# Five steps behind the scores instead of eight, and attention and experts in one block

### Which function is being tuned?

```python
def layernorm(x): m = mean(x); v = var(x); return (x - m) / sqrt(v + 1e-5)

# cross-attention: 16 heads of 8 channels, 64 batches, 128 tokens, 77 context rows
q, k, v = layernorm(x) @ Wq, ctx @ Wk, ctx @ Wv          # split in heads
attn = softmax(where(mask, q @ k.T * 8 ** -0.5, -max))
x = x + tanh(g_xattn) * ((attn @ v) @ Wo)

# experts: 8 of them, two for each token
y = layernorm(x)
scores, idx = top_k(softmax(y @ Wg), 2)
scores = scores / (scores.sum(-1) + 1e-8)
expert_e(y) = (silu(y @ W11[e]) * (y @ W12[e])) @ W2[e]  # 128 -> 256 -> 128
x = x + tanh(g_ffn) * sum_k scores[k] * expert_idx[k](y)
```

### What was edited?

The lags behind the scores are shortened, so that the last step is NB + 4. Some operations move within the step, some waits now ask for the same step's signal. The second block is gone: its engine programs are functions called at the end of the programs of the first block, over its PSUM tensors. The 16 signals of the table and the landed scatters are waited for by name. The gate weights (`gates`) are computed after the last tile instead of before the first.

```diff
-        dest = sb("dest", [P, 2, TOPK], U32)
+        dest = sb("dest", [P, UNROLL, TOPK], U32)
-        attend = Plan(NB, UNROLL, FIRST, LOOP0, NB - 2 * UNROLL, NB + 7)
+        attend = Plan(NB, UNROLL, FIRST, LOOP0, NB - 2 * UNROLL, NB + 4)
...
-            xt_done: (3, -4), xt_copied: (3, -4), pv_done: (-1,), wo_done: (-2, -6), rden_done: (-2,), onorm_done: (-2,),
-            x1_done: (-3,), wo_taken: (4, -7), bn1_done: (4,), bn2_done: (-3,), mv_done: (4, -3), var_done: (4, -3), shift_done: (4, -3),
-            rstd_done: (4, -3), xn1_done: (3,), xn2_done: (-4,), pay_done: (-5,), max8_done: (-6,), ix8_done: (-6,),
-            m8_kept: (-6,), pick_done: (-6,), row8_done: (-7,), prow_done: (-7,), next_done: (-7,), dest_done: (-8,),
-            tok_done: (-8,), high_done: (2,), qh_done: (1,), low_done: (2,), kh_done: (2,), kl_done: (1,), vbd_done: (1,),
+            xt_done: (3, -3), xt_copied: (3, -3), pv_done: (-1,), wo_done: (-2, -4), rden_done: (-2,), onorm_done: (-2,),
+            x1_done: (-3,), wo_taken: (4, -5), bn1_done: (4,), bn2_done: (-3,), mv_done: (4, -3), var_done: (4, -3), shift_done: (4, -3),
+            rstd_done: (4, -3), xn1_done: (3,), xn2_done: (-3,), pay_done: (-4,), max8_done: (-4,), ix8_done: (-4,),
+            m8_kept: (-4,), pick_done: (-4,), row8_done: (-5,), prow_done: (-5,), next_done: (-5,), dest_done: (-5,),
+            tok_done: (-5,), high_done: (2,), qh_done: (1,), low_done: (2,), kh_done: (2,), kl_done: (1,), vbd_done: (1,),
...
+            ps_x = (ps_c, ps_t)
+            ps_h = ps_s
+            ps_y = (ps_ao, ps_bw)
...
+            def experts_sync(sp):
...
+                for r in range(UNROLL):
+                    sp.wait_ge(scat[r], NB // UNROLL * TOPK * 16)
+                sp.wait_ge(s_tab, TAB_TILES)
+                run(sp, experts, step, turn=lambda j, looped: load_table(mybir.EngineType.SP, row_of, 1, 5, j, looped))
...
+            def experts_tensor(pe):
+                pe.wait_ge(s_wffn, (2 + E) * 16)
+                pe.wait_ge(s_tab, TAB_TILES)
...
+            def experts_vector(dve):
...
+                dve.wait_ge(s_wffn, (2 + E) * 16)
+                run(dve, experts, step)
+                gates()
...
             def _(pool):
...
+                    if s.has(-5):
+                        k = s.par(-5)
+                        need(pool, s, wo_taken)
+                        need(pool, s, next_done, -1)
+                        pool.tensor_tensor(out=row8[:, k, :], in0=lrt[:, s.par(0), 1, :], in1=nextrow[:, :], op=ALU.add).then_inc(row8_done, 1)
+                        need(pool, s, row8_done)
+                        pool.tensor_tensor(out=prow[:, k, :, :], in0=pick[:, k, :, :],
+                                           in1=row8[:, k, :].unsqueeze(1).to_broadcast([P, TOPK, E]), op=ALU.mult).then_inc(prow_done, 1)
                     if s.has(1):
...
-                    if s.has(-8):
-                        need(pool, s, pay_done, -3)
+                    if s.has(-5):
+                        need(pool, s, pay_done, -1)
...
                         need(pool, s, dest_done)
                         need(pool, s, tok_done)
...
             def _(act):
...
                         act.activation(probT[:, 512:1024], ps_bw[:, :], ACT.Copy).then_inc(pb_copied, 1)
+                    if s.has(-3):
+                        need(act, s, shift_done)
+                        need(act, s, xt_done, -2)
+                        need(act, s, pay_done, -1)
+                        k = s.slot(0)
+                        act.activation(xn2[:, s.par(-3), :], rows(x_all, s, -3), ACT.Identity, bias=shift[:, k, 1:2],
+                                       scale=rstd[:, k, 1:2]).then_inc(xn2_done, 1)
...
-                        if s.looped or s.has(-9):
-                            act.wait_ge(scat[s.slot(-9)], (s.turn(-9) + 1) * (TOPK * 16))
+                        if s.looped or s.has(-8):
+                            act.wait_ge(scat[s.slot(-8)], (s.turn(-8) + 1) * (TOPK * 16))
...
             def _(pe):
...
+                    if s.has(-1):
+                        need(pe, s, pa_copied)
+                        need(pe, s, vbd_done, -2)
+                        for c in range(NC_A):
+                            ...
+                    if s.has(3) or s.has(-3):
                         need(pe, s, vkq_copied)
                         need(pe, s, xt_copied, -1)
                         if s.has(3):
                             need(pe, s, xn1_done)
                             last = pe.transpose(ps_t[:, 0:P], xn1[:, s.par(3), :], ident[:, :])
...
                     if s.has(-1):
-                        need(pe, s, pa_copied)
...
                         need(pe, s, pc_copied)
...
-                        need(pe, s, xt_copied, -1)
                         need(pe, s, wo_taken)
...
-                        if s.has(-5):
-                            last = pe.matmul(ps_bw[:, D:D + E], xt[:, 1 - s.par(0), P:2 * P], wg_s[:, :], start=True, stop=True)
-                        if s.has(-6):
+                        if s.has(-3):
+                            need(pe, s, xt_copied)
+                            last = pe.matmul(ps_bw[:, D:D + E], xt[:, s.par(0), P:2 * P], wg_s[:, :], start=True, stop=True)
+                        if s.has(-4):
                             need(pe, s, pick_done)
...
             def _(dve):
...
-                    if s.has(-8):
-                        need(dve, s, prow_done, -1)
-                        if s.looped or s.has(-10):
-                            dve.wait_ge(scat[s.slot(-10)], (s.turn(-10) + 1) * (TOPK * 16))
...
+                    if s.has(-5):
+                        need(dve, s, prow_done)
+                        if s.looped or s.has(-9):
+                            dve.wait_ge(scat[s.slot(-9)], (s.turn(-9) + 1) * (TOPK * 16))
```

More of the change, by code:

```diff
@@ L340, in flamingo_block, with load_experts @@
             ps_t = pb("ps_t", [P, 512])
+            ps_x = (ps_c, ps_t)
+            ps_h = ps_s
+            ps_y = (ps_ao, ps_bw)
+            def load_experts(engine, values, which, lag, j, looped):
+                per_turn = experts.unroll // PER
+                shift = (AHEAD + lag - 4 * (1 - which)) // PER
+                first, last = per_turn * j + shift, per_turn * (j + 1) + shift
+                if not looped:
+                    first, last = max(first, 0), min(last, NWORDS)
+                values.clear()
+                if looped or last > first:
+                    some = words[0:1, which, bass.ds(first, per_turn)] if looped else words[0:1, which, first:last]
+                    _, loaded = nc.values_load_multi_w_load_instructions(
+                        some, engines=[engine], min_val=0, max_val=(1 << (EBITS * PER)) - 1,
+                        skip_runtime_bounds_check_because="eight numbers of three bits")
+                    skipped = 0 if looped else first - per_turn * j - shift
+                    for q, word in enumerate(loaded):
+                        for i in range(PER):
+                            values[lag + (skipped + q) * PER + i] = (word, EBITS * i)
@@ new lines, in expert, with load_table @@
+            def expert(values, off):
+                word, at = values[off]
+                return (word >> at) & (E - 1) if at else word & (E - 1)
+            def load_table(engine, values, which, lag, j, looped):
+                n0 = j * experts.unroll
+                first, last = lag, experts.unroll + lag
+                if not looped:
+                    first, last = max(first, -n0), min(last, TILES - n0)
+                values.clear()
+                if last > first:
+                    cols = tile_i[0:1, which, bass.ds(n0 + first, last - first)] if looped else tile_i[0:1, which, n0 + first:n0 + last]
+                    _, loaded = nc.values_load_multi_w_load_instructions(
+                        cols, engines=[engine], min_val=0, max_val=(E - 1, E * SLOTS + (TILES_PAD - 1) * P)[which],
+                        skip_runtime_bounds_check_because="the vector engine has clamped the experts, and the rows follow from "
+                                                          "counts that add up to the tiles")
+                    values.update(zip(range(first, last), loaded))
@@ new lines, in experts_sync, with step @@
+            def experts_sync(sp):
+                row_of = {}
+                def step(s):
+                    if s.has(5):
+                        row = row_of[s.off + 5]
+                        need(sp, s, to_done, -1)
+                        sp.dma_start(xe[:, s.slot(5, 8), :], expert_in[bass.ds(row, P), :]).then_inc(xe_in[s.slot(5, 8)], 16)
+                for r in range(UNROLL):
+                    sp.wait_ge(scat[r], NB // UNROLL * TOPK * 16)
+                sp.wait_ge(s_tab, TAB_TILES)
+                run(sp, experts, step, turn=lambda j, looped: load_table(mybir.EngineType.SP, row_of, 1, 5, j, looped))
@@ new lines, in experts_gpsimd, with step @@
```

(131 more changed lines are left out.)

213 lines of the change are left out of this document (28 added, 185 removed).

### What did one profiled run look like?

The page is one execution under the profiler, slowest core; times in us unless marked ns, Lnnn a source line. Parts: engine busy times, 40 slices in busy tenths (PEclk is TensorE's granted clock), DMA queues, the critical chain, the costliest instruction groups (busy, mean ns, idle before and its releaser), DMA issues. The chain is left out here.

```text
span 731.2 us, 21569 instructions
## 1 busy us (share of the span) xinstructions
PE 629.1 (86%) x5915; PEld 583.9 (80%) x5916; DVE 583.6 (80%) x1889; ACT 427.6 (58%) x1052; POOL 507.1 (69%) x973
## 2 busy tenths in 40 slices
PE   3999999999999999999999971099999999999300
PEld 2799999999999999999999871099999999998300
DVE  3788999999999999999999942556787778776277
ACT  5467777777777777777777651134444444443064
POOL 5533777777777777777777757448888888878500
PEclk9999999999999999999999985589999999999755
DMA  8900111111111111111110000223333333322199
GB/s 227 292 18 18 39 38 36 37 34 38 38 38 35 35 38 33 38 38 38 35 36 28 25 23 31 67 63 89 86 88 85 85 91 89 87 77 81 33 354 331
DMA packets 60551, 54.76 MB, mean 75 GB/s; under 512 B 9261, under 2 KB 51058, under 8 KB 60512
## 3 DMA queue, kind: packets, MB, share of 16 engines
q1 hardware_dynamic: 44224, 30.18, 14.7%
q0 software_dynamic: 8416, 17.06, 7.0%
q10 hardware_dynamic: 7872, 7.06, 3.4%
HBM read 32.01 MB, written 22.71 MB: 75 GB/s over the span
## 5 line engine op out<-in xcount | busy, mean ns | idle before, releaser
L494 POOL DMA_INDIRECT expert_in<-pay,dest x128 | 130.2, 1018 | 53.3 <-issue 52.5
L968 POOL DMA_INDIRECT expert_out<-ye,to x135 | 135.4, 1003 | 31.1 <-POOL to L964 18.7
L1006 PE MATMUL ps_h<-xeT,w1e 128*128 128x128 f32 x1080 | 146.7, 280 | 0.7 <-DVE w1e L1065 0.3
L1006 PEld LDWEIGHTS ps_h<-xeT,w1e 128*128 128x128 f32 x1080 | 133.5, 195 | 3.5 <-issue 2.6
L677 PE MATMUL ps_ao<-vbd,probT 128*128 128x54 f32 x1024 | 122.9, 273 | 0.0
L677 PEld LDWEIGHTS ps_ao<-vbd,probT 128*128 128x128 f32 x1024 | 119.8, 192 | 1.3
L985 ACT ACTIVATE sg<-ps_h 128x256 f32<-128x256 f32 x135 | 51.9, 384 | 90.7 <-PE ps_h L1006 90.1
L824 DVE TENSOR_TENSOR prob<-ps_s,smax 128x1024 f32<-128x1024 f32 (+1 forms) x128 | 96.4, 794 | 2.2
L1051 DVE TENSOR_TENSOR ff<-sg,ps_h 128x256 f32<-128x256 f32 x135 | 56.8, 421 | 49.2 <-ACT sg L985 35.8
L549 ACT ACTIVATE vkq<-ps_t 128x461 f32<-128x461 f32 x64 | 35.7, 557 | 102.6 <-PE ps_t L632 95.9
L816 DVE TENSOR_REDUCE smax<-ps_s 128x16 f32<-128x1232 f32 x64 | 91.5, 1429 | 2.3 <-PE ps_s L620 2.3
(11 more groups left out here) (146 smaller groups left out, 1518.5 us busy)
## 6 DMA issues: line engine op xcount, KB each, us to landing
xe<-expert_in SPq DMA_DIRECT2D x135, 66.0 KB
yk<-expert_out SPq DMA_DIRECT2D x32, 256.0 KB, 6.0
ctxT<-in_ctx ACTq DMA_DIRECT2D x64, 96.0 KB
out<-x_all SPq DMA_DIRECT2D x16, 256.0 KB, 5.6
expert_out<-ye,to POOLq DMA_INDIRECT x135, 2.3
w_s<-in_L_ffn_W SPq DMA_DIRECT2D x2, 1024.0 KB, 10.5
expert_in<-pay,dest POOLq DMA_INDIRECT x128, 2.4
w_s<-in_L_ffn_W SPq DMA_DIRECT2D x8, 128.0 KB, 5.6
```

The lines of the kernel that those rows point to most:

```text
L494: pool.indirect_dma_start(out=expert_in[:, :], out_offset=bass.IndirectOffsetOnAxis(ap=dest[:, s.par(-8), c:c + 1], axis=0), in_=pay[:, s. ...
L968: pool.indirect_dma_start(out=expert_out[:, :], out_offset=bass.IndirectOffsetOnAxis(ap=to[:, s.slot(-3), :], axis=0), in_=ye[:, s.slot(-3 ...
L1006: last = pe.matmul(ps_h[:, s.slot(0), c * P:(c + 1) * P], w1e[:, s.slot(0), c * P:(c + 1) * P], xeT[:, s.slot(0), :], start=True, stop=True)
```

### What were the times without the change?

| | before |
|---|---|
| median of 3 runs | 732.61 us (729.76 to 734.58) |
| profiled execution, its own time | 732.98 us |
| span of its profile | 731.2 us |
| mean granted clock | 0.936 |
| PE busy | 629.1 us (86%) |
| DVE busy | 583.6 us (80%) |
| POOL busy | 507.1 us (69%) |
| ACT busy | 427.6 us (58%) |

### What happened to the run time?

Slower: a run takes 2.6% more time than it did.

The kernel became slower. The changed kernel took 751.54 us (median of 4 runs, 749.08 to 758.47), the kernel before 733.2 us in the same comparison; the ratio is 1.026 with a 95% interval of 1.022 to 1.030. The prediction was 721.4 us, between 714 and 731.

The account below looks back on a forecast made before the run. TensorE was taken to set the pace through attention, with the gain behind the last batch's scores: 732.6 us less 12.5 (10.2 from the tail, 2.32 from the block's end) plus 1.3 gave 721.4 us, between 714 and 731.

Parts of the forecast that it names:

- The pace: Attention stage: TensorE is busy in all of 100 us, its work unchanged, so the stage can only lose, by a new wait.
- The slack: Gate product in each attention step: needs the same step's copy with 0.15 us to spare; 0.02 us lost, some 1.3 in 64 steps.
- the sum: Whole kernel: 732.6 us less 12.5 gained plus 1.3 lost, or 721.4 us.
- The counter case: Attention steps: no slack; the copy and ScalarE's work behind it hold TensorE up 0.25 us per step, 16 us, kernel 736 us.
- The tail: Behind the last batch's scores: three of eight steps go, worth 11.7 us; shortened steps run 1.5 us slower, leaving 10.2.
- The joining of the blocks: End of the first block: VectorE's 2.32 us of idle time is taken away by waits by name.
- The gates: Gate weights moved behind the last tile: they lie beside its scatter and cost nothing; leaving their old place gives little.

### Why was the prediction wrong?

The main cause is shown: the attention step, which TensorE bounds, grew from 6.40 to 6.88 us in the hardware loop and from 6.37 to 6.65 outside it, 27.4 us over 63 steps, while all other stretches together came out 9.5 us shorter. The growth comes from the transposes of the normalized rows, which moved behind the sixteen value products, with the gate product now taking them in the same step. It has two parts: two waits that end just in time, and the work of the transposes themselves in a place where nothing hides it. With both waits taken away (the gate product on rows copied a step earlier, the query halves copied ahead of the transposed rows) the step was 6.56 us and the kernel took 732.1 us; with one transpose put back in its old place too, 6.45 us and 724.4 us. The kernel before took 732.3 us beside these two. Both choose the experts by the logits of the batch before, so they show what the waits cost, and aren't versions to use.

Point by point:

- **The pace.** That TensorE bounds the attention stage, and that the change could only lose there, was right.
- **The slack, the step that failed.** The prediction found 0.15 us between the end of the copy of the transposed rows and the start of the gate product, and took 0.02 us of loss in each step. The measured loss is 0.44 us in the 63 steps (27.4 us), 0.48 in the loop. First, the slack wasn't there. Counted from the first transpose of the probabilities the copy was to end at 3.73 us; it ended at 3.97. The transposed rows are the weights of the gate product, and these are loaded 0.11 us ahead of it: before at 3.79, the product at 3.90. In the changed kernel the load comes at 4.03, with the wait taken away at 3.95. Second, a wait that ends just in time cost far more than the 0.08 us by which it delays its own load. The reading that fits all runs is that it holds TensorE's program, so that what stands behind it (later waits, the address of the mask's rows, the turn of the loop) is no longer worked off while earlier matmuls run. Between the counts and the scores that showed as 0.10 to 0.11 us in straight code (steps 6 to 11 and 57 to 62), 0.20 to 0.25 in three steps of four in the loop and 0.50 to 0.55 in the first of a turn, against 0.05 before in all three. Step 12, the first of the loop, which is reached without a jump back, has 0.24, so the 0.3 us more go with the jump back.
- **The second wait, which the sum left out.** The query halves, which the scores need, are copied by ScalarE behind the transposed rows. They ended 0.36 us before the scores instead of 1.54. Copying them ahead of the transposed rows gave 0.09 us in a step (744.9 us), taking away the gate product's wait 0.08 (746.9 us, here too with the logits of the batch before), both together 0.32 (732.1 us). The two waits end 0.2 us apart, and each removal alone showed about a quarter of what both are worth.
- **What the transposes had covered, left out too.** Ahead of the value products TensorE waits for ScalarE's first copy of the transposed probabilities, which ends 1.27 us behind the first transpose of the probabilities in both kernels. Before, the two transposes filled that wait and cost nothing: what stands behind the value products starts at 3.17 us with them ahead and at 3.16 without. Behind the products they delay all that follows by 0.16 us. With one of them put back alone the step was 6.76 us and the kernel took 743.0 us, where the changed kernel took 751.5.
- **The counter case.** The prediction named ScalarE's late work, the query halves among it, as the way to a slower kernel, and gave it 0.25 us in a step and 736 us. The query halves were right, the size half of what came. The exponentials held nothing up: the first transpose of the probabilities starts 2.26 us behind the scores in both kernels.
- **The tail.** Three steps less were to give 11.7 us less 1.5, so 10.2. From the third copy of the logits on they gave 10.6 us. The two steps ahead of it grew by 3.4 us, which the sum didn't have, and 7.1 us were left. In the first of them the sixteen value products took 3.50 us where they had taken 2.24, in windows of five microseconds with a granted clock of 0.57 and 0.50 (the lower of the two levels, 1.2 GHz) against 0.74 before. How much of the 3.4 is the clock no run isolates.
- **The joining of the blocks.** 2.3 us were forecast; from the table to the first expert product 2.35 us fell away. Joining the blocks alone, with the gates moved, took the kernel from 733.6 to 730.5 us and left the step at 6.40.
- **The gates.** They were to cost nothing behind the last tile. The stretch from the last tile's copy to the first gather grew by 0.74 us, nearly all of it ahead of the last scatter, which starts 3.90 us behind that copy instead of 3.18. The gates alone don't do that: in the kernel with only the blocks joined they stand in the same place, and it is 3.18. So that they cost nothing there held; what costs the 0.7 us stays open.

The Trainium skill, Advanced Engine Details and Errata, section Sequencer Loop, says that engine instructions are pushed into a queue while control instructions run in the sequencer, so that others can be read and queued meanwhile. The trace agrees as far as it goes: register work and loop turns don't show in the gap of 0.05 us before, and show as 0.1 us in every step of the loop and 0.3 us more at its turn once the program is held. The same page gives about 108 ns for a compare-and-branch under Control Flow Timing; no run here times a branch alone. The Trainium skill, Perfetto Trace Analysis, section Optimization Strategy, says that a gap that repeats on the engine that should be saturated can mean too few buffers. Here it meant something else: the gap ahead of the scores went away with two waits, and no buffer was added.

### What carries over to other kernels?

On the engine that sets the pace, a result has to be ready not when the instruction needs it but when the engine's program comes to the wait, well before that; where a wait ends within some tenths of a microsecond of its instruction, expect a loss in every step (two such waits cost 0.32 us here) and multiply it by the steps before a shorter tail is set against it. For a matmul, reckon to the load of its weights, which comes ahead of it. Look also for the next wait fed by the same producer: with only one of two taken away most of the effect stayed hidden. A few steps outside the loop, if the kernel has them, show what the loop's own registers add. And before small work is moved off a place, see whether it filled an idle time there: the profile shows it by what stands on both sides of it.

### What did the runs show of the hardware?

- A wait on TensorE that has only just ended costs more than the time waited. The wait of the gate product delayed the load of its weights by 0.08 us, and the counts followed the product by 0.26 us instead of 0.19. The scores came 0.25 to 0.26 us behind the end of the query halves in straight code, with a gap behind the counts of up to 0.18 instead of 0.05.
- In the hardware loop the same wait costs more: the scores came 0.36 us behind the end of the query halves in three steps of four and 0.65 to 0.70 in the first step of a turn. While TensorE's program ran ahead none of this showed (a gap of 0.05 us in every step, in the loop and outside it). The extra of the turn hangs on the wait of the gate product: with the query halves copied first, the first step of a turn kept a gap of 0.51 us, and where only the gate product doesn't wait it was 0.27 as in the other steps.
- TensorE loads the weights of the gate product 0.11 us ahead of the product where nothing holds it, so a result that serves as weights is needed that much earlier.
- The busy share of TensorE fell only from 100 to 98.13% in 100 us while its matmuls fell from 1014 to 948, 6.5% less. A step's length, the count of instructions in a window or the busy time of the weight loads (91.84 to 86.54) tells such a loss; the share of the matmuls doesn't.
